# ScalarE takes six more rest vectors of the edge stage, VectorE's rest of the output weights moves into that stage's end

## What was changed

Tiles 21, 23, 25, 27, 29 and 31 get their rest vector from ScalarE instead of VectorE. The first half of VectorE's rest of `OUT0` moves from behind tile 33 to before it (tile 32's place in the loop), and the second half from behind the normalisation of z to right behind tile 33.

```diff
-ACT_LO = tuple(range(1, 20, 2))
+ACT_LO = tuple(range(1, 32, 2))
...
                 if j == 32:
                     low("pr_a", pr_lo[:, 0:D], bank[6][:, :], pr_hi[:, 0:D])
-            low_half(OUT0, 0)
+                    low_half(OUT0, 0)
+            low_half(OUT0, 1)
             dve.wait_ge(sem("kv_done"), nth("kv_done", 1))
...
             dve.wait_ge(sem("deg"), 1)
             dve.reciprocal(degr[:, :], deg[:, :]).then_inc(sem("degr"), 1)
-            low_half(OUT0, 1)
             for tt in range(NT):
                 low_turned("z", v_lo, v_hi, tt)
```

## What the kernel has to compute

```python
adj = jnp.zeros((N, N)).at[src, dst].add(1.0)
out = adj @ (node_feats @ W.T + b) / adj.sum(axis=-1, keepdims=True)
...
z = jnp.einsum('bshd,bhdf->bshf', q_prime, kv)
z = z / (normalizer[..., None] + 1e-06)
return z.reshape(b, s, h) @ W_out + b_out
```

## The kernel as it stood

| what | before |
|---|---|
| time, median of 3 runs | 265.36 us (265.34 to 265.82) |
| the profiled execution's own time | 265.89 us |
| its span | 264.0 us |
| TensorE (PE) busy | 257.9 us, 98% |
| VectorE (DVE) busy | 208.5 us, 79% |
| ScalarE (ACT) busy | 136.8 us, 52% |
| granted TensorE clock | 1.0 |
| share of the chain that ended last | PE 87%, DVE 10%, ACT 1%, issue 1% |

### Its profile

How to read it: one execution, slowest core, us unless ns; L and a number is a source line. 1 busy time by engine, 2 the same in 40 slices (tenths; PEclk the granted TensorE clock), 3 DMA queues, 4 the chain that set the end, 5 groups by cost and what they waited for, 6 DMA issues and landing times.

```text
span 264.0 us, 4305 instructions
## 1 busy us (share of the span) xinstructions
PE 257.9 (98%) x1571; PEld 224.8 (85%) x1571; DVE 208.5 (79%) x401; ACT 136.8 (52%) x210; POOL 17.4 (7%) x29
## 2 busy tenths in 40 slices
PE   7999999999999899999989999999999999999995
PEld 7999888887777689997878989889898998989874
DVE  6959899899899699868788999996766768683244
ACT  6577745867344256586145975454455544452022
POOL 3100000000100128000040000000000000000010
DMA  5996422004424349414401736884454740000002
GB/s 137 388 375 262 181 60 99 0 2 159 159 73 149 139 159 341 139 42 159 159 0 24 295 99 215 328 318 159 159 186 164 268 141 35 0 0 0 2 0 79
DMA packets 7756, 37.32 MB, mean 141 GB/s; under 512 B 1593, under 2 KB 1849, under 8 KB 3774
## 3 DMA queue, kind: packets, MB, share of 16 engines
q1 hardware_dynamic: 7598, 37.10, 39.4%
q10 hardware_dynamic: 144, 0.03, 0.1%
HBM read 36.60 MB, written 0.52 MB: 141 GB/s over the span
## 4 chain that ended last, share of the span: by engine, by line
PE 87%; DVE 10%; ACT 1%; issue 1%; POOL 0%; DVEq 0%; POOLq 0%; ACTq 0%
PE bank L425 21%; PE bank L427 20%; PE bank L426 20%; PE bank L493 5%; PE bank L443 4%; PE bank L432 3%; PE bank L434 3%; PE bank L492 3%; DVE w_lo L1225 2%; PE bank L468 2%; DVE wide_lo L1217 1%; PE bank L546 1%; PE bank L505 1%; PE bank L928 1%; PE bank L940 1%
## 5 line engine op out<-in xcount | busy, mean ns | idle before, releaser
L1225 DVE TENSOR_TENSOR w_lo<-raw,w_hi 128x2048 fp32r<-128x2048 f32 x29 | 66.0, 2286 | 12.4 <-ACT w_hi L973 12.3
L973 ACT ACTIVATE w_hi<-raw 128x2048 fp32r<-128x2048 f32 x30 | 57.2, 1914 | 18.9 <-PE bank L427 18.9
L425 PE MATMUL bank<-xT_hi,w_hi 128*128 128x256 f32 x176 | 50.5, 287 | 0.0
L427 PE MATMUL bank<-xT_hi,w_lo 128*128 128x256 f32 x176 | 49.7, 282 | 0.0
L426 PE MATMUL bank<-xT_lo,w_hi 128*128 128x256 f32 x176 | 49.7, 282 | 0.0
L425 PEld LDWEIGHTS bank<-xT_hi,w_hi 128*128 128x128 f32 x176 | 33.6, 191 | 0.8 <-DVE w_lo L1225 0.3
L426 PEld LDWEIGHTS bank<-xT_lo,w_hi 128*128 128x128 f32 x176 | 33.6, 191 | 0.4
L427 PEld LDWEIGHTS bank<-xT_hi,w_lo 128*128 128x128 f32 x176 | 33.6, 191 | 0.0
L425 PE MATMUL bank<-w_hi,wide_hi 128*128 128x512 f32 x80 | 31.9, 398 | 0.0
L1074 ACT ACTIVATE fa<-bank,colsb 128x256 f32<-128x256 f32 x40 | 16.6, 475 | 29.2 <-PE bank L427 29.2
L427 PE MATMUL bank<-w_hi,wide_lo 128*128 128x512 f32 x80 | 31.6, 395 | 0.0
(11 more groups left out here) (338 smaller groups left out, 547.2 us busy)
## 6 DMA issues: line engine op xcount, KB each, us to landing
raw<-stream SPq DMA_DIRECT2D x31, 1024.0 KB, 4.8
raw<-stream SPq DMA_DIRECT2D x8, 256.0 KB, 5.7
xs<-x SPq DMA_DIRECT2D x2, 256.0 KB, 5.1
rows<-rows SPq DMA_DIRECT2D x1, 512.0 KB, 8.2
rows<-rows SPq DMA_DIRECT2D x1, 256.0 KB, 5.2
out<-xs SPq DMA_DIRECT2D x1, 256.0 KB, 2.0
out<-xs SPq DMA_DIRECT2D x2, 128.0 KB, 1.9
b2s<-b SPq DMA_DIRECT2D x1, 192.0 KB, 8.0
```

The lines of the kernel that those rows point to most:

```text
L425: pe.matmul(o, a_hi, b_hi, start=first, stop=False)
L427: return pe.matmul(o, a_lo, b_hi, start=False, stop=last)
L973: act.activation(w_hi[i % SLOTS][:, :], raw[:, r % RAWS, :], ACT.Copy).then_inc(sem("hi_cut"), 1)
L1225: dve.tensor_tensor(w_lo[i % SLOTS][:, :], raw[:, raw_index(i) % RAWS, :], f32(w_hi[i % SLOTS][:, :]), ALU.subtract).then_inc(sem("raw_use ...
```

## A guess before measuring

The prediction took TensorE to bound the kernel where the change acts, without a gap from 30 to 70 us. Its sum was 265.36 + 0.9 = 266.3 us, with z about 1.0 us late, range 265.6 to 266.8 us.

## Timing with the edit

The edit hardly moved the run time (+0.35%).

The changed kernel takes 266.46 us (median of 11 runs, 265.91 to 267.03) against 265.36 us (11 runs, 264.62 to 265.96). The ratio is 1.0035 with a 95% interval of 1.0022 to 1.0048, so the change costs 0.93 us (0.6 to 1.3 us): slower, by more than the measurement is uncertain.

The account below looks back on a forecast made before the run.

Parts of the forecast that it names:

- the six vectors gain nothing by themselves: VectorE, tiles 21 to 31: about 0.32 us saved on each of six tiles, 1.9 us in all, gains nothing by itself.
- ScalarE's cut of the first half projection would not move, so that the saved 1.9 us become a longer wait,: ScalarE's cut stays at 50.32 us, VectorE's start behind it at 50.9 us; saved time becomes a longer wait there.
- the first half ahead of tile 33 makes a stall of about 0.5 us: Tile 33's last VectorE vector moves from 52.06-52.47 to about 53.1-53.6 us, stalling TensorE about 0.5 us.
- the second half makes z 1.0 us late, the first stall included,: VectorE's key-value rest ends near 57.4 us, TensorE needs it at 56.52 us; z starts about 1.0 us late.
- the room behind the normalisation of z, which the second half leaves, gives nothing back: The half taken away at 60.27 us stood in time VectorE would else wait for the turned z; nothing comes back.
- The way named for a faster end,: ScalarE cuts projection a microsecond or more sooner; raw buffer free 6 us sooner lets weights come earlier: 264.7 us; faster 0.08.

## Looking back

### Why the prediction was right

The forecast was 266.3 us, slower, with a range of 265.6 to 266.8 us; measured were 266.46 us (ratio 1.0035, 1.0022 to 1.0048). The main cause: the change puts VectorE's cuts of the output weights, 1.13 us each, ahead of two results that TensorE, which had no gap here, takes up at once: the last vector of the last edge tile (tile 33) and the rest of the key-value product, which the attention products z need. In the trace tile 33 starts 0.75 us late and z 0.96 us late. The VectorE time freed to pay for the cuts is lost in a wait for ScalarE, and with that wait shortened the loss was gone: 265.60 us beside 265.62 us.

- **That the six vectors gain nothing by themselves** was right. With them alone moved the kernel took 265.51 us beside 265.57 us (ratio 1.0002, 0.9986 to 1.0017). TensorE had no gap between 30 and 70 us that a faster VectorE could close.
- **That ScalarE's cut of the first half projection would not move, so that the saved 1.9 us become a longer wait,** was right, with less of it in this one wait than the prediction had. The cut starts 1.91 us ahead of the second key-value product after and 1.90 us before; VectorE's wait for it grew from 0.93 to 1.94 us. That the cut stood so exactly still was taken and not worked out, and there luck helped: ScalarE got past its last wait for VectorE 0.82 us earlier (6.73 instead of 5.91 us ahead of that product), and two of the six vectors, 0.4 us each, stand between that wait and the cut. Only 1.0 of the 1.9 us shows up in VectorE's wait for it; most of the rest went in other waits for ScalarE, 1.47 us instead of 1.14 for the query's activation and a new 0.34 us ahead of the value rest. With the halves alone moved, and no vector, the time was 266.61 us, with a wait of 0.93 us again: the vectors had paid for nothing. On the other side, with the whole change and this one cut placed ahead of ScalarE's two vectors for tile 31 and of its cut of the bias rows, the wait was 0.63 us and the kernel took 265.60 us beside 265.62 us. That run shows the cause most directly.
- **That the first half ahead of tile 33 makes a stall of about 0.5 us** had the mechanism right and was somewhat low. Tile 33 starts 0.75 us late. The prediction had the vector ready at 53.6 us and tile 33 due near 53.1 us, by the chain of waits; the timeline has its first matmul at 52.94 us, and after the change the matmul starts 0.10 us behind the vector's end (52.51 against 52.41 us). With both, 53.60 + 0.10 - 52.94 gives 0.76 us. With the six vectors and this half alone in their new places the kernel took 266.60 us beside 265.57 us (1.0036).
- **That the second half makes z 1.0 us late, the first stall included,** was right: 0.96 us. Of this 1.0 us the sum took only 0.9 and gave no reason for it; the trace kept 0.88 us to the end of the span. The key-value rest ended 0.06 us ahead of z before (56.36 against 56.42 us), so there was no room for a cut of 1.13 us. With the six vectors moved and both halves behind tile 33, tile 33 came on time and TensorE waited 0.88 us ahead of z; the kernel took 266.75 us (1.0047). The two losses do not add up, and the prediction had that right with its 1.0 us for both. VectorE's row from tile 33 to the key-value rest runs beside TensorE's own 3.5 us from tile 33 to z. Where the first half alone had moved, z was 0.84 us late and VectorE stood still for 0.91 us in this row, waiting for ScalarE's cut of the adjacency, which itself waits for tile 33. The second half fills this wait, so that it adds only 0.12 us.
- **That the room behind the normalisation of z, which the second half leaves, gives nothing back** was right. VectorE now waits 1.16 us for ScalarE there, and of the 0.96 us at z the span kept 0.88.
- **The way named for a faster end,** an earlier cut on ScalarE and an earlier weight load, gave no gain. ScalarE's cut did not come earlier by itself. Transfers did (107 GB/s from 50 to 60 us, before 2 GB/s), and the kernel was slower all the same. With ScalarE's cut moved 1.3 us earlier by hand the kernel came back to the time before and no further, since TensorE had no gap to give there.

The Trainium skill's page "Trainium Architecture — The Big Picture", in its table of the five engines, says that on trn2 VectorE is up to about 3 times as fast as ScalarE in simple arithmetic per element. For a rest vector of 128x256 this trace shows much less: 0.49 us on ScalarE, 0.41 us on VectorE. The exchange was cheap, then, and the runs above put the loss on the place of the halves in VectorE's order.

### What to carry to other kernels

Work taken off an engine gains nothing if that engine meets a wait for another one further on and the other one does not come sooner (here 1.9 us saved, and 265.51 us beside 265.57 us). Look for the next wait on its timeline: if the instruction that ends it doesn't move, the saving ends there, and work put behind that wait delays what follows it, up to its whole length. Before moving work ahead of a producer of the bounding engine, measure how much earlier the product is ready than it is used (here 0.06 us at the rest of the key-value product, for a cut of 1.13 us). And before two traces are compared, lay them over each other at an instruction ahead of the change, since their starts can differ by more than the effect (here 1.18 us against 0.96 us).

### What the hardware showed that was not expected

The profiled execution after was 1.18 us ahead of the one before when it reached the changed part. The lead arises in the first microseconds, in the same instructions: the last row of the first fence below and the last of the second are the same matmul, at 7.42 and at 6.25 us. Chain of waits before, edge tiles 0 and 1 (512 columns in L493):

```profile
5.47 0.43 PE bank L493
...
6.11 0.43 PE bank L493
...
6.96 0.34 PE bank L493
...
7.42 0.24 PE bank L493
```

Chain of waits after:

```profile
5.08 0.23 PE bank L493
...
5.43 0.23 PE bank L493
...
6.25 0.23 PE bank L493
```

In the execution before, the matmuls take 0.43 us for 512 columns until about 7.0 us, then 0.23 to 0.24 us; in the one after they take 0.23 us from 5.08 us on. The engine had been idle until its first matmul, at 1.68 us before and 1.69 us after, and busy without a gap from there, so the points at which it reached full rate lay at least 1.9 us apart in two executions with the same work. The rows give a granted clock of 1.00, the level of 2.4 GHz, for these stretches (2 to 5 and 5 to 7 us) in both traces, so here the clock row did not show what the durations of the matmuls do. The Trainium skill's page "TensorE: Matmul & The Clock Gate", section "Part 1: The HAM clock gate", has the array at 1.2 GHz from idle and at 2.4 GHz once it has been busy; the durations agree with that (0.43 against 0.23 us).

The common point (the start of the second key-value product) lay at 51.04, 51.62, 51.76, 51.91, 52.12, 52.22 and 52.30 us in the seven traces, a spread of 1.26 us that is no property of the kernels. It is there before 7.6 us: from the first matmul of tile 2 to the common point all seven traces take 44.64 to 44.75 us. It is about as wide as the spread of the runs of one kernel (264.62 to 265.96 us before, 265.91 to 267.03 us after). Whether the start explains that spread too was not tested.
